# Loading the second convolution's first eight units channel by channel during the first convolution

### What does this kernel compute?

```python
# x: (8, 8, 1024, 1024) f32; L0_conv_w: (8, 1, 13, 13); L1_conv_weight: (8, 8, 3, 3)
def _gn(v, G=4, eps=1e-5):            # group norm: 4 groups of 2 channels, over the whole image
    g = v.reshape(B_, G, C_ // G, H_, W_)
    m = jnp.mean(g, axis=(2, 3, 4), keepdims=True)
    s = jnp.var(g, axis=(2, 3, 4), keepdims=True)
    return ((g - m) / jnp.sqrt(s + eps)).reshape(v.shape)

x = x + conv13x13_depthwise(_gn(x), L0_conv_w)              # reflect padding
x = x + conv3x3(_gn(x), binarized(L1_conv_weight)) + bias   # edge padding; sign(w) * mean|w|
return x
```

### What was edited?

The loads of units 0 to 7 are cut by channel: each piece takes one channel's rows of both windows, 128 KB, into every eighth partition. The pieces of channels 0 to 6 are issued three to a step from step 76 on, two channels before the end (the last channel starts at step 84): first channels 0 to 5 of units 4 to 7 and of units 0 to 3, then channel 6 of all eight. The pieces of channel 7 are issued in the last four steps, two units to a step, after the last channel's first tile has been stored. From unit 8 on the loads are as before. A unit's load now counts eight pieces in place of two windows, so the waits on it count anew.

```diff
+        def unit_loaded(u):
+            return yin_loaded[u % UN], 16 * C + (32 * (u // UN - 1) + 16 * len(windows(u)) if u >= UN else 0)
...
+            def load_channel(u, c):
+                q = (c * (H + Y1_GAP) + 2 * STEP * u) * W
+                src = bass.AP(y1.tensor, y1.offset + q, [[W, WIN], [STEP * W, 2], [1, W]])
+                sp.dma_start(yin[u][c::C, :].rearrange("q (w e) -> q w e", w=2), src).then_inc(yin_loaded[u], 16)
+
             def load_unit(u):
                 s = u % UN
-                if u >= UN:
-                    sp.wait_ge(*unit_added(u - UN))
+                sp.wait_ge(*unit_added(u - UN))
...
-            LEAD_U = UN
-            FIRST_UNITS = range(PARTS * CHUNKS - LEAD, PARTS * CHUNKS)
+            order = [*range(UN // 2, UN), *range(UN // 2)]
+            EARLY = [(u, c) for u in order for c in range(NCH - GROUP_CH)] + [(u, NCH - 2) for u in range(UN)]
+            FIRST, LATE = PARTS * (CHUNKS - TILES) - 2 * LEAD, PARTS * CHUNKS - LEAD
             for m in range(-LEAD, PARTS * CHUNKS):
...
-                if m in FIRST_UNITS:
-                    sp.wait_ge(*tile_stored(CHUNKS - TILES))
-                    load_unit(FIRST_UNITS.index(m))
                 if ahead < CHUNKS:
                     stack_side(m + LEAD)
...
+                for u, c in EARLY[3 * (m - FIRST):3 * (m - FIRST) + 3] if m >= FIRST else ():
+                    sp.wait_ge(signs_ready, 1)
+                    sp.wait_ge(*tile_stored(TILES * c))
+                    load_channel(u, c)
+                if m >= LATE:
+                    sp.wait_ge(*tile_stored(CHUNKS - TILES))
+                    for u in range(2 * (m - LATE), 2 * (m - LATE) + 2):
+                        load_channel(u, NCH - 1)
             store_tile(CHUNKS - 1)
 
-            sp.wait_ge(signs_ready, 1)
-            for u in range(4, LEAD_U):
-                load_unit(u)
             for n in range(CHUNKS - Y_TILES, CHUNKS):
                 sp.wait_ge(*tile_stored(n))
-            for u in range(LEAD_U, UNITS):
+            for u in range(UN, UNITS):
                 load_unit(u)
```

More of the change, by code:

```diff
@@ L82, in build @@
     from contextlib import ExitStack
-    from concourse import mybir
+    from concourse import bass, mybir
     F32, F16 = mybir.dt.float32, mybir.dt.float16
@@ L562, in split_unit @@
                 nw = len(windows(u))
-                act.wait_ge(yin_loaded[v], 32 * (u // UN) + 16 * nw)
+                act.wait_ge(*unit_loaded(u))
                 if u == 2:
@@ L619, in _ @@
             act.wait_ge(tables_ready, 1)
-            act.wait_ge(yin_loaded[0], 32)
+            act.wait_ge(*unit_loaded(0))
             for ws, cs in FIRST_PIECES:
@@ L624, in _ @@
             window_borders(0, 0, 2, first_split_ready)
-            act.wait_ge(yin_loaded[1], 32)
+            act.wait_ge(*unit_loaded(1))
             first_high(1, slice(0, 2), slice(0, CB), u_hi_ready)
@@ L889, in _ @@
             dve.wait_ge(tables_ready, 1)
-            dve.wait_ge(yin_loaded[0], 32)
+            dve.wait_ge(*unit_loaded(0))
             for n, (ws, cs) in enumerate(FIRST_PIECES):
@@ L895, in _ @@
                 low_windows(0, ws, cs, first_lo_ready)
-            dve.wait_ge(yin_loaded[1], 32)
+            dve.wait_ge(*unit_loaded(1))
             normalise_windows(1, slice(0, 2))
```

### Where does the old version spend its time?

How to read it: one execution, slowest core, us unless ns; L and a number is a source line. 1 busy time by engine, 2 the same in 40 slices (tenths; PEclk the granted TensorE clock), 3 DMA queues, 4 the chain that set the end, 5 groups by cost and what they waited for, 6 DMA issues and landing times.

```text
span 645.8 us, 7633 instructions; the slowest of 8 cores (635.7 to 645.8 us)
## 1 busy us (share of the span) xinstructions
PE 545.1 (84%) x2722; PEld 253.9 (39%) x2722; DVE 532.0 (82%) x583; ACT 410.4 (64%) x453; POOL 153.5 (24%) x69
## 2 busy tenths in 40 slices
PE   0019989899988999898999999699879788888995
PEld 0004434344433444343444444245434344444443
DVE  3779999899999799999899863678758677776893
ACT  0036677488676596775877784577666666766670
POOL 1036443534435344253634420000000000000000
PEclk9999999899999999999999999699999999999998
DMA  8976999989999989978677768999999999999986
GB/s 232 313 228 164 301 292 283 292 226 290 279 274 273 269 226 287 275 216 212 156 190 195 199 175 215 262 243 328 301 318 311 328 310 312 324 320 323 335 314 207
DMA packets 113131, 171.09 MB, mean 265 GB/s; under 512 B 7373, under 2 KB 73805, under 8 KB 113093
## 3 DMA queue, kind: packets, MB, share of 16 engines
q1 hardware_dynamic: 104160, 137.04, 77.7%
q10 hardware_dynamic: 8933, 33.56, 13.6%
HBM read 77.90 MB, written 67.11 MB: 225 GB/s over the span
## 4 chain that ended last, share of the span: by engine, by line
PE 37%; DMA 26%; DVE 22%; SPq 5%; issue 5%; ACT 3%; DVEq 0%; ACTq 0%
PE acc L410 25%; DMA x<-y 21%; PE acc L418 8%; DVE halves L735 7%; DVE xbn L656 4%; DMA x<-in_xb 3%; DVE yst L748 3%; SPq L290 3%; PE acc L455 2%; SPq L251 2%; ACT halves L569 2%; DMA y<-yst 2%; DVE yst L824 2%; ACT x L574 1%; DVE weights L720 1%
## 5 line engine op out<-in xcount | busy, mean ns | idle before, releaser
L410 PE MATMUL acc<-halves,weights 128*128 128x512 f16 x1152 | 271.4, 386 | 14.9 <-DVE yst L748 7.7
L455 PE MATMUL acc<-x,sign 128*128 128x512 f16 x584 | 177.5, 386 | 27.3 <-ACT x L595 22.5
L410 PEld LDWEIGHTS acc<-halves,weights 128*128 128x128 f16 x1152 | 112.7, 99 | 157.2 <-DVE yst L748 14.7
L807 DVE TENSOR_TENSOR x<-halves,x 128x2048 f16<-128x2048 f32 (+2 forms) x39 | 84.1, 2157 | 51.8 <-ACT x L574 48.0
L735 DVE SCALAR_TENSOR_TENSOR halves<-x,gain,halves 128x1040 f16<-128x1040 f32 x64 | 112.2, 1754 | 16.6 <-ACT halves L499 16.5
L363 POOL TENSOR_TENSOR mixed<-x 128x1040 f32<-128x1040 f32 x32 | 68.0, 2124 | 192.3 <-DVE halves L735 182.5
L569 ACT ACTIVATE halves<-x,shift_n,gain_y 128x2048 f32<-128x2048 f32 (+1 forms) x35 | 72.4, 2068 | 58.2 <-DMA x<-y 58.1
L516 ACT ACTIVATE square_buf<-yst,unlevel 128x1024 f16<-128x1024 f32 x64 | 72.8, 1138 | 49.8 <-DVE yst L748 49.8
L418 PE MATMUL acc<-sides,weights 128*128 128x512 f16 x384 | 98.8, 380 | 1.0 <-DMA sides<-halves 0.9
L656 DVE BATCH_NORM_STATS2 xbn<-x 128x6 f32<-128x508 f32 (+1 forms) x128 | 80.0, 666 | 16.2 <-DMA x<-in_xb 15.8
L363 POOL TENSOR_TENSOR x<-x 128x1040 f32<-128x1040 f32 x32 | 85.1, 2661 | 28.7 <-DVE mv L666 26.0
(11 more groups left out here) (81 smaller groups left out, 339.3 us busy)
## 6 DMA issues: line engine op xcount, KB each, us to landing
x<-y SPq DMA_DIRECT2D x73, 512.0 KB, 23.8
y<-yst SPq DMA_DIRECT2D x32, 1024.0 KB, 6.5
x<-in_xb SPq DMA_DIRECT2D x56, 520.0 KB, 6.7
sides<-halves SPq DMA_DIRECT2D x192, 130.0 KB, 4.4
y<-yst ACTq DMA_DIRECT2D x26, 896.0 KB, 12.0
y<-mixed ACTq DMA_DIRECT2D x9, 896.0 KB, 11.7
x<-in_xb SPq DMA_DIRECT2D x8, 585.0 KB, 7.1
bandf<-in_band SPq DMA_DIRECT2D x8, 384.0 KB, 6.0
```

The costliest lines, as they stand in the source:

```text
L410: nc.tensor.matmul(sums(part)[:, a:a + 4, :], wt[k % 2][:, w:w + P], part_rows(src[r])[:, a:a + 4, j:j + J_OUT], start=(j == 0 and wt is w ...
L455: mm = nc.tensor.matmul(out, wt, src[:, c0 + tap - 1:c1 + tap - 1, 1:1 + J_OUT], start=first, stop=last)
L807: nc.vector.tensor_tensor(dst[:, ws, 1, cs, 1:1 + J_OUT], src, dst[:, ws, 0, cs, 1:1 + J_OUT], ALU.subtract).then_inc(ready, 1)
```

### How fast was the old version?

| what | value |
|---|---|
| times of 3 runs | 645.06, 644.25, 695.2 us |
| the profiled execution's own time | 647.56 us |
| span of its slowest core | 645.8 us (cores 635.7 to 645.8) |
| TensorE busy | 545.1 us, 84% |
| VectorE busy | 532.0 us, 82% |
| ScalarE busy | 410.4 us, 64% |
| HBM read, written | 77.90 MB, 67.11 MB |
| loads from `y1` | 73 of 512 KB, 23.8 us from issue to landing (median) |
| chain that ended last | PE 37%, DMA 26%, DVE 22%; DMA x<-y 21% |

### Faster or slower?

New time over old: 1.006, so slower.

The changed kernel took 649.28 us (median of 7 runs, 648.2 to 650.27); the kernel before, run beside it, 645.06 us. The ratio is 1.006, 95% interval 1.0043 to 1.0078: slower by 2.8 to 5.0 us. The 695.2 us among the runs before is an execution in a slower state of the chip and is left out of this comparison.

What follows compares the result with a forecast made beforehand. Transfers were taken to set the end: first addition near 427, then 200 us at 318 GB/s and some 2 us of starvation give 629; with 1 to 2 us lost earlier, 631 us, range 621 to 641.

Steps and rivals of the forecast that it cites:

- they also take 1.8 us of the queue in each step; ... I expect TensorE to lose 0 to 2 us: First part: three 128 KB pieces take 1.8 us of issuing per 3.5 us step; sides issued ahead, TensorE loses 0 to 2 us.
- should end near 427: Start of the second part: unit 0's addition, held up before by the last store until 429.6 us, ends near 427 us.
- less than 23 us: Second part: 7.3 MB leaves the full stretch, 23 us at 318 GB/s; not all returns, as unit 8's load waits.
- 202 us from the end of that addition: After 427 us: 29.9 MB of loads and 33.6 MB of stores, 200 us at 318 GB/s, plus some 2 us of starvation.
- 2 lost earlier: First part: TensorE's expected loss, put at 1 to 2 us in the sum, raising 629 to 631 us.
- The way it was said to end slower: First part: issuing queue blocks, sides come late, 19 steps stretch from 3.5 to 5 us, giving 660 us.
- a full ring: Issuing queue: a full ring blocks it, as it did for most of 12.58 us before the change.
- the over 2% that had the chance of 0.06: Whole kernel: outcome slower by over 2%, chance 0.06; within 2% had 0.39, faster by over 2% 0.55.
- Fill them, hardly more: First part, DMA engines at 0.71, later 0.75: three 128 KB pieces in a step of about 3.5 us just fill them.

### Why was the prediction wrong?

**The main cause.** The forecast was 631 us, and 649.3 was measured. The 64 small loads (pieces) took the issue time that SyncE's queue needs for the first part's stores and for its side copies, the DMAs that stack `sides` for TensorE's matmuls. In three steps TensorE needs 10.42 us; the queue's seven issues took 6.15 of that. Nine pieces at 0.62 us add 5.6, which already makes 11.8; measured, with the gaps between issues and somewhat longer side copies, one such round of the queue took 13.2 us. The sides came late, TensorE waited, and the group statistics, with which the second part starts, were ready 8.6 us later; the last store was issued 13 us after its rows (on the slowest core), and the first unit's addition started 11.4 us later (medians of eight cores). Of the 8.6 us, 5.8 are waits for sides; on four of the cores TensorE's mean granted clock also fell to 0.93 from 375 to 400 us, a mix of its two levels (1.00 before), behind such waits. With 64 loads of only 0.5 KB each added to the kernel before, TensorE waited as long for sides (5.6 us) and the kernel took 662.4 us, with eight loads of 512 KB of its own also ahead of the last store; with 32 of them the median core did not wait for sides at all, and the kernel took 648.9 us.

**The step that failed: "they also take 1.8 us of the queue in each step; ... I expect TensorE to lose 0 to 2 us".** The 1.8 us was right (1.87 us for three pieces). But it was set against a step of 3.5 us as if the queue were empty. The queue was already busy for 59% of the time, and the trace of the kernel before showed that; there, too, the chain that ended last ran from issue to issue of this queue, from 394.0 to 414.8 us. A lead of several steps does not help against a queue that is 2.8 us too slow in every three steps: on the slowest core TensorE's first wait for sides ended at 381 us, 36 us after the first piece had been issued, and further waits followed at 395 and 407 us.

**The first addition "should end near 427".** It ended at 440.8 us on the slowest core (429.6 before), and time was lost in two places. The statistics came 8.6 us later, and from there to the start of the addition it took 18.6 instead of 16.1 us (medians of eight cores), since the last store stood behind 16 pieces in the queue. I had seen that loads ahead of that store held it up before (3.65 us) and took it that they would be gone; they had become more and smaller. With the last stores issued ahead of those pieces the kernel took 650.4 us: then unit 0's pieces were late instead.

**What held.** The second part is bound by transfers, and taking 7.3 MB out of it pays less than 23 us, because unit 8's load waits for unit 0's addition. I had 202 us from the end of that addition (629 less 427); 204.6 was measured on the median core (207.0 less the addition's own 2.35), 9.7 us shorter than before. Most of the gain that was forecast for this part came, and the late addition took it away. The forecast's numbers came from the slowest core. There the 18.4 us that it missed in the profiled execution (649.4 us) are 11.8 up to the end of the first addition (440.8 against 427 plus 2 lost earlier), 4.8 behind it (206.8 against 202), and 1.8 by which the execution is longer than the span of its slowest core, which the sum left out.

**The way it was said to end slower** was a queue that blocks and so sends the sides late, 660 us from steps stretched from 3.5 to 5 us. The late sides came, but not because the queue blocked: 40 pieces landed after a median of 3.0 us and took a median of 0.57 us to issue, and what was missing was issue time. Before the change two loads had kept the queue for 12.58 us, which the forecast put down to a full ring; the trace shows that one issue took 11.9 us, and not what held it. The steps were stretched by 0.45 us on average (8.6 over 19), less than a third of the 1.5 us feared, and the kernel was slower, but by 0.6% and not by the over 2% that had the chance of 0.06.

**Room on the DMA engines.** "Fill them, hardly more" reckoned with 318 GB/s, a figure of the second part. With the pieces issued by GpSimd the engines were full at 257 GB/s in the first part, with a share of 1.06, sides landed after 8.2 us instead of 3.1, the statistics came as late as with the change, and the kernel took 643.5 us, 0.3% less than before. So relieving the queue gave back some 6 of the 18 us that the forecast missed, and even then only a small part of the forecast gain was to be had in these steps. That full engines are the whole reason for the rest was not tested by itself. The Trainium skill, on the page "DMA: Bandwidth & Descriptors", section "Issuing engines are not separate DMA queues", says that loads from several engines run on the same 16 DMA engines and that spreading them saves only the time to initiate them, "which is usually small relative to the DMA itself". The first half agrees with the 8.2 us here. The second holds for a single piece (0.62 us to issue with the gap behind it, 3.1 to land), and yet the sum of those issues is what slowed this kernel.

### What carries over to other kernels?

Before loads are cut into smaller ones, add up all that their queue issues in one period of the loop, waits left out, and compare it with the period; a lead of some steps hides a late issue once, but not a queue that is too slow. What a queue must send on time (here the sides and the last store) sets how many other loads may stand in it. Take the rate for moved bytes from the stretch into which they go, not from the one they leave.

### What did the runs show of the hardware?

- SyncE's issue of a load took a median of 0.57 us whether it moved 0.5, 16, 128 or 512 KB (0.62 with the gap behind it); single ones took longer, up to 11.9 us for 512 KB before the change.
- From 345 to 405 us the side copy right behind a store of 1 MB took 1.8 to 2.9 us to issue before the change and 2.5 to 3.4 with it, where later copies took as little as 0.46; with full engines it took up to 8.9 us.
- The engines were full at 318 to 320 GB/s in the second part, but at 242 to 257 in the first, where packets are smaller (before the change, 12,910 of 15,199 packets from 345 to 405 us were under 2 KB, and 611 of 6,822 from 480 to 560).
